# Four rows through four layers: layer 1 of the next row between two units of layer 2, layers 0 and 3 between tiles, GpSimd without work

## The edit

One list, `BLOCKS`, now fixes the order of all tiles, and every engine's code is written out from it:

- The order is: layer 1 of row 0, units 0 and 1 of row 0, and then for each further row b its layer 1, the third unit of row b-1, and its own units 0 and 1; the last block is the third unit of row 3. All 112 tiles are numbered through.
- Layer 0 of row 1 stands with `down` of layer 1's last tile; layer 0 of row b+1 (b = 1, 2) behind the second tile of row b's second unit; layer 3 of row b-1 behind the third tile of row b's first unit. Layer 3 of row 2 is split around the last `down`, and only row 3's stands wholly behind it.
- GpSimd gets no work. Mixing, masks, `x_lo` and the addition of layer 3's base go to VectorE, `x_hi` and layer 3's `w_hi` to ScalarE. VectorE does these in `between`, behind the second half of the `w_lo` split of a tile.
- Row 0's mixed weight for layer 0 is summed by TensorE alone (eight blocks), and VectorE masks it straight from PSUM.
- The first three lora products stand behind layer 0 of row 0, the fourth ahead of tile 4. It lies in `act_ps[1]`, so `up(5)` waits until ScalarE has copied it, behind `hid_hi(4)`.
- The block addition stands behind the first half of the next `w_lo` split.
- Silu and gelu alternate with the blocks, so ScalarE loads a table at seven changes (`prime`).
- SP loads row 0's x behind two blocks of layer 0's weight and the mask ahead of the last two; the outputs of rows 0 and 1 are stored in mid-kernel.
- Layer 0's weight and mask are laid out by output halves, so that a half is contiguous.

```diff
+BLOCKS = [(1, 0, 0), (2, 0, 0), (2, 0, 1)]
+for row in range(1, B):
+    BLOCKS += [(1, row, 0), (2, row - 1, 2), (2, row, 0), (2, row, 1)]
+BLOCKS += [(2, B - 1, 2)]
+TILES = [(n, k, i, *BLOCKS[k]) for k in range(len(BLOCKS)) for i, n in enumerate(range(FIRST[k], FIRST[k] + SIZE[k]))]
...
         def lora_bank(b):
-            return (act_ps if b < 2 else lin_ps)[:, b % 2, :]
+            return [acc_ps[:, 1, :], act_ps[:, 1, :], lin_ps[:, 1, :], act_ps[:, 1, :]][b]
...
@@ SyncE @@
-            with sp.Fori(0, NUNITS) as k:
...
+            for n, k, i, layer, b, u in TILES:
...
+                if (layer, u, i) == (2, 1, 5) and b >= 1 and b < B - 1:
+                    store((b - 1) * CB, b * CB)
+            store((B - 2) * CB, len(L3_PIECES))
...
@@ TensorE @@
             def up(n, xh, xl, before=None):
...
+                if n == TILES1 + 1:
+                    pe.wait_ge(w3_lora_ready, B)
...
             sum_row0()
-            lora(0)
-            lora(1)
-            layer0(0)
-            lora(2)
-            lora(3)
+            layer0(0, 0)
+            layer0(0, 1)
+            for b in range(B - 1):
+                lora(b)
-            for n in range(N1):
...
-            with pe.Fori(0, NUNITS) as k:
...
+            for n, k, i, layer, b, u in TILES:
+                if n == TILES1:
+                    layer0(1, 0)
+                    down(n - 1)
+                    layer0(1, 1)
+                    lora(B - 1)
+                up(n, *x_parts(b), x_block(layer, b) if i == 0 else None)
+                if n >= 1 and n != TILES1:
+                    down(n - 1)
+                if (layer, u, i) == (2, 1, 1) and 1 <= b < B - 1:
+                    layer0(b + 1, 0)
+                    layer0(b + 1, 1)
+                if (layer, u, i) == (2, 0, 2) and 1 <= b < B - 1:
+                    layer3(b - 1, 0)
+                    layer3(b - 1, 1)
+            layer3(B - 2, 0)
+            down(NT - 1)
+            layer3(B - 2, 1)
+            layer3(B - 1, 0)
+            layer3(B - 1, 1)
...
@@ ScalarE @@
+            for n, k, i, layer, b, u in TILES:
...
+                activate(n, func_of(k), b1[:, b, BU + i:BU + i + 1] if layer == 1 else 0.0)
+                if n + AHEAD < NT:
+                    split_weights(n + AHEAD)
...
+                if k >= 2 and i == 1 and BLOCKS[k - 1][0] == 1:
+                    split_x(2, BLOCKS[k - 1][1], 0)
...
+                split_hidden(n)
...
+                if k >= 2 and i == 1 and BLOCKS[k - 1][0] == 1:
+                    split_x(2, BLOCKS[k - 1][1], 1)
...
+                if k == 1 and i == 0:
+                    copy_lora(B - 1)
...
+                if i == SIZE[k] - 1 and n + 1 < NT and func_of(k + 1) != func_of(k):
+                    prime(k + 1)
...
@@ VectorE @@
+            def between(n, k, i, layer, b, u):
+                if n == 0:
+                    sum_w0(1, 5)
+                    sum_w0(1, 6)
+                if n == 1:
+                    sum_w0(1, 7)
+                    mask_w0(1)
+                if n == 2:
+                    split_x0(1)
+                    split_w0(1)
+                if n == TILES1 - 1:
+                    add_block(0)
+                    split_x(2, 0)
...
+                if k >= 2 and i == 1 and BLOCKS[k - 1][0] == 1:
+                    split_x(2, BLOCKS[k - 1][1])
+                if k >= 2 and i == 1 and BLOCKS[k - 1][0] == 2 and BLOCKS[k - 1][2] == 2:
+                    split_x(3, BLOCKS[k - 1][1])
+                if (layer, b, u) == (2, 0, 1):
+                    sum_w0(2, i)
...
+            for n, k, i, layer, b, u in TILES:
...
+                hidden(n, b1[:, b, BG + i:BG + i + 1] if layer == 1 else None)
+                if n + AHEAD < NT:
+                    split_weights(n + AHEAD, 0)
+                if i == 0 and k >= 2:
+                    add_block(k - 1)
+                split_hidden(n)
+                if n + AHEAD < NT:
+                    split_weights(n + AHEAD, 1)
+                between(n, k, i, layer, b, u)
...
@@ GpSimd @@
-        @block.gpsimd
-        def _(pool):
...
```

More of the change, by code:

```diff
@@ L45 @@
 DOWN0 = 2 * D
-N1 = B * TILES1
 NUNITS = B * UNITS2
@@ L298, in wait @@
                 def wait(c):
[L299 to L304, removed]
-                return wait
-            def up(n, j, xh, xl, before=None):
-                hi, lo = w_hi[:, j % SPLIT, :], w_lo[:, j % SPLIT, :]
+                    pe.wait_ge(x_hi_ready[layer], b * CB + c + 1)
@@ L310, in up @@
+                    pe.wait_ge(x_lo_ready[layer], b * CB + c + 1)
+                return wait
+            def up(n, xh, xl, before=None):
+                hi, lo = w_hi[:, n % SPLIT, :], w_lo[:, n % SPLIT, :]
                 pe.wait_ge(w_hi_ready, n + 1)
                 pe.wait_ge(w_lo_ready, n + 1)
-                if not isinstance(n, int) or n >= 2:
+                if n >= 2:
                     pe.wait_ge(act_ready, n - 1)
-                product(act_ps[:, j % 2, :], hi, lo, [c * P for c in range(CB)], xh, xl, True, True, act_done, before)
@@ L315, in up @@
-                if not isinstance(n, int) or n >= 2:
-                    pe.wait_ge(hid_ready, n - 1)
[L317 to L321, removed]
+                if n == 1:
+                    pe.wait_ge(w3_lora_ready, 2)
+                if n == TILES1 + 1:
+                    pe.wait_ge(w3_lora_ready, B)
@@ L323, in down @@
+                product(act_ps[:, n % 2, :], hi, lo, [c * P for c in range(CB)], xh, xl, True, True, act_done, before)
+                if n >= 2:
+                    pe.wait_ge(hid_ready, n - 1)
+                if n == 1:
+                    pe.wait_ge(w3_lora_ready, 3)
+                product(lin_ps[:, n % 2, :], hi, lo, [D + c * P for c in range(CB)], xh, xl, True, True, lin_done)
+            def down(n):
+                _, k, i, _, _, _ = TILES[n]
                 pe.wait_ge(hid_lo_ready, n + 1)
-                if first and not (isinstance(unit, int) and unit == 0):
-                    pe.wait_ge(unit_added, unit)
@@ L406, in _ @@
-            for b in range(1, B):
-                layer3(b)
+            layer0(0, 0)
[17 more added lines that the diff above has]
+                    layer3(b - 1, 1)
@@ L690, in diagonals @@
                 dve.wait_ge(ident_in, 16)
[L691 removed]
+                for g in range(E):
                     dve.tensor_scalar(diag[:, g, :], ident[:, :], cond(0, g), None, ALU.mult).then_inc(diag_ready, 1)
[L694 to L705 removed]
@@ L744, in unit2 @@
-            def unit2(k, row, first=False, last=False):
-                for i in range(TILES2):
-                    def between():
-                        if first:
-                            add_l1(B - 1)
-                        else:
-                            add_l2(k - 1, row)
-                    tile(tile2(k, i), i, None, not last or i + AHEAD < TILES2, between if i == 0 else None)
-            unit2(0, None, first=True)
-            with dve.Fori(1, NUNITS - 1) as k:
-                unit2(k, dve.snap((k - 1) // UNITS2))
```

540 lines of the change are left out of this document (237 added, 303 removed).

## The computation

```python
def layer0(x, y):            # a weight mixed for each row
    w_bot = einsum('bg,got->bot', y, weight * mask)
    return einsum('bnt,bot->bno', x, w_bot) + bias
def layer1(x, y):            # one expert for each row, the argmax; H = 512
    up   = x @ W_up[e].T + b_up[e]
    gate = x @ W_gate[e].T + b_gate[e]
    return (silu(up) * gate) @ W_down[e].T + b_down[e]
def layer2(x, y):            # the top two of eight experts and a shared one; I = 1024
    mlp = lambda g, u, d: (gelu(x @ g) * (x @ u)) @ d
    return w[0] * mlp(expert 0) + w[1] * mlp(expert 1) + mlp(shared)
def layer3(x, y):            # a base weight and low-rank parts mixed for each row
    return x @ W_base.T + b_base + 2 * sum_e y[e] * (x @ A[e].T) @ B[e].T
```

## Baseline

| | us |
|---|---|
| median of three runs | 536.03 |
| profiled execution, first to last instruction | 535.1 |
| TensorE busy in it | 506.0 |
| VectorE, ScalarE, GpSimd busy | 362.2, 241.3, 98.3 |

### Its profile

The page is one execution under the profiler, slowest core; times in us unless marked ns, Lnnn a source line. Parts: engine busy times, 40 slices in busy tenths (PEclk is TensorE's granted clock), DMA queues, the critical chain, the costliest instruction groups (busy, mean ns, idle before and its releaser), DMA issues.

```text
span 535.1 us, 7145 instructions
## 1 busy us (share of the span) xinstructions
PE 506.0 (95%) x2155; PEld 405.9 (76%) x2155; DVE 362.2 (68%) x559; ACT 241.3 (45%) x372; POOL 98.3 (18%) x63
## 2 busy tenths in 40 slices
PE   6797988898999999899999998999999989999997
PEld 2475865686888888688888886888888778888886
DVE  4999999969865575755656557565665665656545
ACT  3464552462444445344444543444454444454430
POOL 1968694209400000200000002000000200000000
PEclk9999998998999999989999998999999999999999
DMA  8931312131423323232332332223223233230004
GB/s 253 385 96 32 106 49 72 53 106 59 119 88 103 103 88 91 69 105 88 99 107 80 98 108 67 88 88 118 88 88 110 66 105 101 88 92 25 0 1 158
DMA packets 20604, 51.38 MB, mean 96 GB/s; under 512 B 2928, under 2 KB 3568, under 8 KB 20592
## 3 DMA queue, kind: packets, MB, share of 16 engines
q1 hardware_dynamic: 20592, 51.24, 30.6%
HBM read 49.13 MB, written 2.10 MB: 96 GB/s over the span
## 4 chain that ended last, share of the span: by engine, by line
PE 85%; DVE 8%; issue 4%; DMA 2%; SPq 1%; ACT 1%; DVEq 0%
PE act_ps L290 10%; PE lin_ps L290 9%; PE lin_ps L291 9%; PE acc_ps L290 9%; PE lin_ps L292 9%; PE acc_ps L291 9%; PE act_ps L292 9%; PE act_ps L291 9%; PE acc_ps L292 9%; DMA w<-w_in 2%; DVE w_lo L619 1%; DVE hid_lo L637 1%; DVE w_sum L583 1%; DVE w_lo L611 1%; DVE hid L631 1%
## 5 line engine op out<-in xcount | busy, mean ns | idle before, releaser
L619 DVE TENSOR_TENSOR w_lo<-raw,w_hi 128x384 fp32r<-128x384 f32 (+1 forms) x222 | 152.5, 692 | 0.0
L629 DVE TENSOR_TENSOR hid<-lin_ps,act 128x512 f32<-128x512 f32 x96 | 66.2, 690 | 123.5 <-PE lin_ps L292 123.5
L429 ACT ACTIVATE hid_hi<-hid 128x512 fp32r<-128x512 f32 x112 | 70.8, 632 | 128.8 <-DVE hid L629 96.9
L423 ACT ACTIVATE act<-act_ps 128x512 f32<-128x512 f32 x96 | 57.4, 598 | 120.5 <-PE act_ps L292 120.5
L290 PE MATMUL act_ps<-x_hi,w_hi 128*128 (+1 forms) x228 | 90.0, 395 | 18.4 <-issue 13.5
L637 DVE TENSOR_TENSOR hid_lo<-hid,hid_hi 128x512 fp32r<-128x512 f32 x112 | 83.4, 745 | 21.8 <-ACT hid_hi L429 21.7
L417 ACT ACTIVATE w_hi<-raw 128x768 fp32r<-128x768 f32 x112 | 93.9, 838 | 0.0
L290 PE MATMUL lin_ps<-x_hi,w_hi 128*128 (+1 forms) x228 | 90.7, 398 | 0.0
L291 PE MATMUL lin_ps<-x_lo,w_hi 128*128 (+1 forms) x228 | 90.5, 397 | 0.0
L292 PE MATMUL lin_ps<-x_hi,w_lo 128*128 (+1 forms) x228 | 90.4, 397 | 0.0
L292 PE MATMUL act_ps<-x_hi,w_lo 128*128 (+1 forms) x228 | 89.5, 393 | 0.0
(11 more groups left out here) (91 smaller groups left out, 399.0 us busy)
## 6 DMA issues: line engine op xcount, KB each, us to landing
raw<-w_in SPq DMA_DIRECT2D x112, 384.0 KB, 3.0
w<-w_in SPq DMA_DIRECT2D x8, 256.0 KB, 7.6
x<-x_in SPq DMA_DIRECT2D x4, 512.0 KB, 8.2
out<-x SPq DMA_DIRECT2D x7, 256.0 KB, 2.4
mask<-mask_in SPq DMA_DIRECT2D x1, 256.0 KB, 6.6
base<-base_in SPq DMA_DIRECT2D x1, 256.0 KB, 10.1
out<-x SPq DMA_DIRECT2D x2, 128.0 KB, 2.2
lora_b<-lora_b_in SPq DMA_DIRECT2D x1, 128.0 KB, 6.9
```

The costliest lines, as they stand in the source:

```text
L423: act_e.activation(act[:, j % 2, :], act_ps[:, j % 2, :], func, bias=bias).then_inc(act_ready, 1)
L429: act_e.activation(hid_hi[:, j % 2, :], hid[:, j % 2, :], ACT.Copy).then_inc(hid_hi_ready, 1)
L619: ins = dve.tensor_tensor(w_lo[:, j % SPLIT, a:z], raw[:, j, a:z], w_hi[:, j % SPLIT, a:z].bitcast(F32), ALU.subtract)
L629: ins = dve.tensor_tensor(hid[:, j % 2, :], lin_ps[:, j % 2, :], act[:, j % 2, :], ALU.mult)
```

## Measured

The kernel now needs 4.9% less time.

The changed kernel takes 510.35 us (median of four runs, 510.08 to 510.51) where the kernel before took 536.58 beside it: a ratio of 0.9505, interval 0.9486 to 0.9524. The forecast was 513.5 us. The profiled execution spans 508.5 us and took 510.25.

The account below looks back on a forecast made before the run. TensorE's own work was taken as the bound, its idle time and lower clock as the prize. Terms summing to -22.45 us took the 535.1 us span to 512.6; 0.9 more for the median gave 513.5 us, range 506 to 520.

Parts of the forecast that it names:

- Interleaved rows and stretch B: Layer 1 with layer 0, 27.73 to 123.68: minus 16.1 us; three times 24 tiles, GpSimd's gaps gone: minus 11.8.
- S: Start of the first layer-0 matmul, at 18.85 us before: no change, plus or minus 1.5 us.
- S to up(0): From the first layer-0 matmul to up(0): 5.8 us, for layer 0 (2.95) and three lora pairs (2.85).
- Tiles 2 to 4: Early waits: layer 0 of row 1 for w0_lo 0.75 us, down(3) for hid_lo 1.1; together plus 1.85.
- the lora pair: The fourth lora product, moved later, behind the start-up: plus 0.95 us.
- The wait of up(5): Before tile 5, TensorE idles until ScalarE has copied the fourth lora product: plus 2.1 us.
- one fall: Lower TensorE clock behind the gap before up(5), counted once: plus 2.0 us, with 0 and 2.0 as ends.
- Tables: Six more ScalarE table loads where silu and gelu alternate, 1.40 us each: TensorE loses nothing.
- Tail: Behind the last down, half a layer 3 (1.4 us) covers part of 2.35 us of latency: plus 0.95.
- The median over the span: Whole kernel: the median time stands 0.9 us over the profiled execution's span.
- code fetch: All loops written out: exposed instruction fetches stop TensorE, 588 us; chance 0.04.
- the gaps stay: Row changes: VectorE's spare is too small and TensorE stalls as before, 525 us; chance 0.1.

Follow-up runs that it names:

- the trial: The changed kernel with twelve pairs of GpSimd scalings and additions beside the early tiles, 21 to 65 us, into unread buffers: 514.26 us, ratio 0.9592.

## Looking back

### Why the prediction was right, and where its sizes were off

The forecast span was 512.6 us; it measured 508.5. By the prediction's own steps:

- **Interleaved rows and stretch B (-16.1 and -11.8).** Confirmed in size by the clean stretch from 56.45 to 478 us. The reason was half of the cause. "I take GpSimd's operations on SBUF, running beside VectorE's, as the cause" holds at the row changes only where both halves of w_lo stand behind the block addition. The prediction used the new order in its latency count ("hid and half a w_lo until 1.3") and gave the change of it no price; it is worth 13.9 us on the kernel before. That -11.8 still came out is because the diff applies both cures. The -16.1 was put down to layer 1 moving into the steady stream; 8.6 to 10.7 us of it come with GpSimd's splits taken away and the rows in their old order. In the early tiles contention costs time even with the new order (4 to 5 us in the trial).
- **S (the mis-sized term).** I held it at 18.85, as "no change", with 1.5 either way; it came at 15.57, 3.3 earlier. I counted "From 12.10, when block 4 is there, four more take 1.74, 1.74, 0.99, 0.99", to 17.6, and three steps of 0.4. In fact the blocks from 9.33 on follow without a gap at 0.94 us a product (ten matmuls, two a product, in 4.70 us) at a granted clock of 1.00, end at 14.03, and S comes 1.54 later. In the profile before, that clock was 0.50 from 12 to 14 us. But the way to S did not go over TensorE's products there. The chain that ended last, in the kernel before:

```profile
5.04 8.31 DMA w<-w_in
13.38 1.91 DVE w_sum L590
15.39 1.00 DVE w_sum L595
16.41 0.48 DVE w_sum L600 x2
17.09 0.77 DVE w_masked L605
17.87 0.43 ACT w_hi L436
```

S stands 5.5 us behind the landing of the seventh block, and VectorE's own sums fill most of that. In three variants of the kernel before that block landed at 11.84, 11.99 and 12.28, and S came at 17.29, 17.36 and 17.72: 5.4 to 5.5 us behind it in each, at a granted clock of 1.00 from 12 to 14 us in two and 0.50 in the third, so the clock did not set S. The changed kernel and its variants lie between 15.25 and 16.09. So 1.1 to 1.5 us of the miss is the late landing in the row that I read, and the other 1.7 to 2.1 us are a real gain of the change. "VectorE's own sums for row 0 leave the path" names it, without a price. The first of them took 1.90 us beside GpSimd's x_lo, which ran from 12.66 to 15.00; the same scaling takes 0.48 in the changed kernel (L560). This is read from the chains; no run changes that part alone.

- **S to up(0).** The second matmul of up(0) starts at 21.27, so the first is worth a start 0.23 earlier, at 21.04: 5.5 behind S for 5.8.
- **Tiles 2 to 4 (+1.85, and +0.95 for the lora pair).** The brackets show 0.28 and 0.61, at the two places named, for 0.75 and 1.1. But a bracket does not hold all that a wait costs. Counted by starts, 21.04 to the end of up(4) at 45.53 is 24.5 us; the 96 matmuls of full width in it are worth 21.8, and 2.7 is left for the waits and the lora pair, forecast as 2.8.
- **The wait of up(5) (+2.1) and one fall (+2.0).** 2.09 in the bracket, 2.25 by starts (45.53 to 47.78), and 1.6 us. The fall is not certain: with the same 2.09 us gap, runs of the trial with one GpSimd scaling stood at a mean clock of 1.000 and 508.6 to 508.8 us, or at 0.997 and 509.9 to 510.1.
- **Tables (0).** Right: nine loads of 1.28 us, as forecast; the next instruction starts 1.30 us after the start of the load (42.50 to 43.80), and the activation waits for TensorE. The drain of about 1.38 us behind each load that the Trainium skill ("ScalarE: Activation LUTs", on what ACT_TABLE_LOAD costs) adds is not in this trace.
- **Tail (+0.95).** 0.92 in the bracket, 1.1 by starts. Right, and avoidable.
- **The median over the span (+0.9).** The profiled runs list 1.75 us between span and time; the 0.9 also held that the profiled execution of before was above its median. This gives back 0.9 of the miss.

The sizes add up to -3.3 for S, -0.3 for the way to up(0), -0.1 for the tiles and the lora pair, +0.15 for the wait, -0.4 for the fall and +0.15 for the tail, -3.8 us; -4.1 were measured.

Of the rivals, code fetch and "the gaps stay" fell: neither shows a gap. "Nothing new stalls" was wrong too, as the waits did come; its 507.6 lies as near to the time as the forecast only because S paid for them.

What stays open: why the clock falls behind some gaps of 2 us and not behind others of the same length. The changed order of the rows with GpSimd's whole work was not tried, so what the interleaving is worth by itself is not shown.

### What to carry to other kernels

A stretched instruction costs time only where something waits for it. Before an engine is emptied, look at what stands in the late engine's queue between the collision and the consumer: one line moved ahead of the collision was worth 13.9 us here. And where a term starts from an arrival in a single execution, take its spread before it is held fixed, and follow the chain back from the row: here it went over another engine than the one that was counted.

### What the hardware showed that was not expected

I had read the long w_lo as slowed by GpSimd. The rows say that it waits until GpSimd's instruction is over. Ends of GpSimd's operation and of the w_lo beside it: 225.22 and 225.64 in the earlier trace rows; 165.74 and 166.15, then 168.43 and 168.85, with GpSimd at the row ends; 167.86 and 168.28 with both halves behind. In these four pairs VectorE ends 0.41 to 0.42 us after GpSimd each time; in the first three it started 0.2, 0.35 and 0.9 us after GpSimd. hid, with one operand in PSUM, ran in 0.68 us at 166.08, in the midst of GpSimd's subtraction. The Trainium skill ("SBUF — State Buffer", section "SBUF: two separate sides") says this: a VectorE operation with two SBUF inputs and a GpSimd operation that reads SBUF exclude each other for a whole instruction, and the later one blocks. The traces agree for the case that VectorE starts second. With that rule read as it stands, the two halves in series behind the addition (4.04 us for both instead of twice 0.55) could have been worked out ahead.
